# A two-layer decoder on eight cores: buffers per half, places taken as they come free, single late software loads, value steps over two key tiles

## The chip, the cores and the metric

One Trainium2 chip, eight cores, one batch element on each core, no traffic between cores. The metric is the device time of the slowest core in microseconds (us); lower is better.

## The reference

For each of the eight batch elements x is 512 x 256 in float32. Six residual steps follow one another, each on a layer norm of x:

```python
x = x + L0_attn(norm(x))          # 16 heads of 16, rotary positions, causal
x = x + L0_xattn(ctx, norm(x))    # keys and values from ctx, 512 x 512
x = x + L0_ffn(norm(x))           # silu(gate) * up, hidden 768
x = x + L1_attn(norm(x))          # causal, with a position bias per head
x = x + L1_xattn(norm(x), ctx, fside, mask)   # softmax(masked) * fside
x = x + L1_ffn(norm(x))           # weights and activations quantised, gelu, hidden 1024
```

Every attention is softmax(q k^T / 4 + ...) v, then an output projection.

## The kernel before, in words

**Units.** The 512 positions are cut into two halves of 256. One step of the decoder on one half is a unit: unit 2k is step k on the first half, unit 2k+1 on the second. Units 0 and 1 are the rotary attention, 2 and 3 the cross attention, 4 and 5 the gated step, 6 and 7 the biased causal attention, 8 and 9 the weighted (masked) attention, 10 and 11 the ternary step. Unit n needs unit n-2 (the same half, one step earlier). The second half of a causal attention also needs the keys and values of the first; the cross attentions take keys and values from ctx.

**An attention unit.** Layer norm (`stats`, `rstd`, `norm`), transposition (`turn_x`, `take_x`), projections `project` q, k, v in float32. q and k are split into bfloat16 parts (`cast1`, `part1`, `cast2`, `part2`) and SyncE moves the parts into stacked layouts `qs` and `ks` by transfers (`stack`). Then for each of four groups of four heads: a `search` on TensorE (scores by query), the row maximum on VectorE (`max`; in the weighted attention a custom instruction, L1008), its negative turned (`neg`, `turn_neg`, `take_neg`) and moved into rows of `qs` by a transfer (`max_rows`); then for each key tile of 128 keys two `scores` steps on TensorE, two `exp` on ScalarE into `probs`, and a `values` step, in which four matmuls with 32 output partitions each run side by side in the array (`tile_position`). A group ends with `save`, `gather`, `norm_o`; a unit with `turn_o`, `take_o`, `out`, `add`. In the weighted attention the probabilities are multiplied by `gT` between `exp` and `values` (`weigh`, L782, half of the heads on VectorE, half on GpSimd) into `wprobs`. For head groups 1 to 3 of it the row totals come from a second exponential over the search bank on ScalarE (`total`, L859); for group 0 a matmul with `ones_right` (L1301) sums them beside the values. A causal first half has two key tiles, everything else four, so there are 112 value steps.

**What sets the order.** A planner (`Plan`, L160 to L463) runs on the host while the program is built. It holds a cost for each operation and a list of what it depends on, and fills each engine's queue operation by operation: among those of the engine that can start first it takes one within `PATIENCE` of the earliest, by rank (the longest path to the end) less `EAGER` times the start. `HURRY` (L174 to L181) adds an offset to the rank by stage and unit. On the chip each engine runs its queue in that order and waits on semaphores.

**Places.** Search and projection results share a ring of five PSUM banks (`RING`, L54); two banks hold scores (`E_BANKS`, L53), one (`acc`) the value sums. `scores`, `exp`, `probs` (three places, L56), `values` and `save` run in one fixed order over all units (`CELLS`, `pair_before`): unit 7 follows unit 6, unit 8 follows unit 7. `top` and `mrows` have four places in the order of all groups, `o_sum` two, `o_norm`, `oT`, `inv`, `bn`, `mv`, `rstd` one, shared by both halves.

**Loads.** GpSimd issues the loads that convert integers: three for the gated weights one behind another once the keys of unit 1 are stacked (L712 to L717), two for the mask once `out` of unit 0 has run (L720 to L723). SyncE issues all others.

Of the kernel before, what the change touches and what calls it, by code (L numbers as in the profile page):

```python
# [25 lines left out]
P = 128  # L26
# [26 lines left out]
E_BANKS = 2  # L53
RING = 5  # L54
SUMMED_BY_PRODUCT = (0,)
PROBS = 3  # L56
# [61 lines left out]
CELL_NO = {x: i for i, x in enumerate(CELLS)}  # L118
# [18 lines left out]

def last_scores(n):
    return [("scores", *last_cell(n), i) for i in range(2)]


def pair_before(u, i, back):

    k = 2 * u + i - back
    return (*CELLS[k // 2], k % 2)
# [15 lines left out]
class Plan:  # L161
# [5 lines left out]
    PATIENCE = {"act": 0, "dve": 250, "pool": 150, "pe": 0, "sp": 250}  # L167
    EAGER = 5.0
    STAGE = {**dict.fromkeys(("stats", "rstd", "norm", "turn_x", "take_x"), "front"),
             **dict.fromkeys(("search", "max", "total", "neg", "turn_neg", "take_neg", "max_rows"), "search"),  # L170
             **dict.fromkeys(("scores", "exp", "weigh_v", "weigh_p", "values", "save"), "weights"),
             **dict.fromkeys(("gather", "norm_o", "turn_o", "take_o", "out", "add", "residual"), "merge"),
             **dict.fromkeys(("project_v", "take_v"), "v")}
    HURRY = {**{("other", n): v for n, v in {0: 1500, 1: 6700, 2: 1800, 3: -10200, 4: 1800, 5: -300, 6: -2300, 8: -19200, 9: 6800, 11: 8300}.items()},  # L174
              **{("front", n): v for n, v in {1: 72400, 2: 476000, 3: 18900, 4: -35700, 5: -258600, 6: 97400, 8: 2500, 9: 40600, 10: -2800, 11: 139200}.items()},
              **{("merge", n): v for n, v in {0: 61400, 1: -4300, 2: 1800, 5: 96400, 6: -400, 8: 12100, 9: -1000}.items()},
              **{("q", n): v for n, v in {0: 2900, 1: -93200, 2: -53600, 3: 10800, 6: 51700, 7: 27200, 8: 664500, 9: 372400}.items()},
              **{("k", n): v for n, v in {0: 1400, 1: -195400, 2: 9000, 3: -4300, 6: -3000, 7: -5400, 8: 95800, 9: -700}.items()},
              **{("v", n): v for n, v in {0: -5000, 1: -3400, 2: -89400, 3: 18100, 6: -113600, 7: 900, 9: -39900}.items()},
              **{("search", n): v for n, v in {0: -127800, 2: -46100, 6: -200, 7: -900, 8: 2500, 9: 1200}.items()},  # L180
              **{("weights", n): v for n, v in {1: -527200, 2: 700, 3: 200, 6: -2400, 7: -400, 8: -2600, 9: 1600}.items()}}  # L181
    TABLE, SWITCH = {"exp": "exp", "total": "exp", "silu": "silu", "gelu": "gelu"}, 1300

    def __init__(self):
        self.engine, self.cost, self.late, self.deps, self.drain, self.work = {}, {}, {}, {}, {}, {}
        self.describe()
        self.schedule()

    def op(self, name, engine, cost, deps=(), late=None, drain=None, work=0):
# [3 lines left out]
        self.deps[name] = [d for d in deps if d is not None]  # L193
        if drain:
            self.drain[name] = drain

    def describe(self):
        act, dve, pool = (lambda c: 55 + 0.84 * c), (lambda c: 62 + 1.05 * c), (lambda c: 100 + 2.05 * c)
        op = self.op
        op(("load_x", 0), "sp", 500, work=1200)  # L200
        op(("load_qk", 0), "sp", 500, [("load_x", 0)], work=2500)
        op(("load_ident",), "sp", 500, [("load_qk", 0)], work=300)
        op(("load_bias", 0), "sp", 500, [("load_ident",)], work=200)
        op(("load_x", 1), "sp", 500, [("load_bias", 0)], work=1200)
        op(("load_rope", 0), "sp", 600, [("load_x", 1)], work=1300)
        op(("load_vo", 0), "sp", 1050, [("load_rope", 0)], work=2800)
        op(("load_rope", 1), "sp", 600, [("load_vo", 0)], work=1300)
        op(("load_consts",), "sp", 1800, [("load_rope", 1)], work=1500)
        op(("load_ctx",), "sp", 650, [("load_consts",)], work=2500)
        op(("load_qk", 1), "sp", 500, [("load_ctx",), ("stack", 0, "q", 0)], work=2500)  # L210
        op(("load_bias", 1), "sp", 500, [("load_qk", 1)], work=200)
        op(("load_vo", 1), "sp", 1050, [("load_bias", 1), ("stack", 0, "k", 2)], work=2800)
        for a in (2, 3):
            free = [("out", second_half(a - 2)), ("add", second_half(a - 2))]
# [11 lines left out]
        op(("vinit",), "pool", 1000, [("values", *last_cell(second_half(CROSS)))])  # L226
        op(("mask",), "dve", 700, [("load_mask",), ("norm", 3)])
        op(("mask_neg",), "dve", 700, [("load_mask",), ("norm", 3)])
        op(("load_gated",), "pool", 4000, [("stack", 1, "k", 2)], late=12000)
        op(("load_mask",), "pool", 3000, [("out", 0)], late=12000)  # L230
        self.ternary(act, dve, pool)

    def front(self, n):
# [4 lines left out]
        op(("stats", n), "dve", 950, [ready, ("norm", n - 1) if n else None])  # L238
# [14 lines left out]
    def attention(self, n, act, dve, pool):  # L253
# [4 lines left out]
        for x, order in (("q", QUERY_ORDER), ("k", KEY_ORDER)):  # L258
# [19 lines left out]
            if x == "k" and a >= 2:  # L278
                free = last_scores(second_half(a - 2))
# [5 lines left out]
        op(("take_v", n), "dve", dve(512), [("project_v", n)] + ([("values", *last_cell(second_half(a - 2)))] if a >= 2 else []))  # L285
        stacked = [("slopes", n)] + [("stack", m, x, part) for part in range(3) for x, ms in (("q", [n]), ("k", key_units(n))) for m in ms]
        for g in range(G):
            no = GROUP_NO[n, g]
            old = GROUPS[no - 4] if no >= 4 else None
            chunks = search_chunks(n)  # L290
            for i, (qt, keys, heads) in enumerate(chunks):
# [3 lines left out]
                   + ([("neg", *old)] if old else [])  # L295
# [3 lines left out]
            op(("neg", n, g), "dve", 275, [("max", n, g, i) for i in range(len(chunks))] + ([("turn_neg", *old)] if old else []))  # L299
# [3 lines left out]
            for kt in key_tiles(n):  # L303
                u = CELL_NO[n, g, kt]
                width = HALF - first_query(n, kt)
                extra = (200 if width > P else 130) * on_diagonal(n, kt) + 225 * is_weighted(n)
                for i in range(2):
                    op(("scores", n, g, kt, i), "pe", 229 * width / HALF + extra, [("max_rows", n, g)] + ([("mask",)] if is_weighted(n) else [])
                       + ([("exp", *pair_before(u, i, E_BANKS))] if 2 * u + i >= E_BANKS else []))
                    op(("exp", n, g, kt, i), "act", act(2 * width), [("scores", n, g, kt, i)]  # L310
                       + ([("values", *CELLS[u - PROBS])] if u >= PROBS else []))
                ready = [("exp", n, g, kt, i) for i in range(2)]
                if is_weighted(n):
                    old_w = CELLS[u - 2]
                    wait = [("values", *old_w)] if is_weighted(old_w[0]) else []
                    op(("weigh_v", n, g, kt), "dve", 150 + dve(2 * width), [("exp", n, g, kt, 1), ("load_g",)] + wait)
                    op(("weigh_p", n, g, kt), "pool", 200 + pool(2 * width), [("exp", n, g, kt, 0), ("load_g",)] + wait)
                    ready += [("weigh_v", n, g, kt), ("weigh_p", n, g, kt)]
                first = kt == 0
                saved = [("save", *GROUPS[no - 1])] if first and no else [("values", *CELLS[u - 1])] if u else []  # L320
                passes = 2 if is_weighted(n) and not totals_by_act(n, g) else 1
# [1131 lines left out]
```

## Time and profile before

| | us |
|---|---|
| median of 3 runs | 404.88 (403.12 to 406.35) |
| the profiled execution | 404.67 |
| its span on core 7, the slowest | 402.9 |
| spans of the eight cores | 394.7 to 402.9 |

The profile shows core 7. An engine's busy time is a sum over its instructions; matmuls overlap one another, and their ends are modelled.

### The profile page before, as it was taken

The numbers are of one execution on the slowest core, as the hardware profiler recorded it, in microseconds if no ns is written. First come the engines' busy times: TensorE is split into PE (matmuls) and PEld (weight loads), VectorE is DVE, ScalarE is ACT, GpSimd is POOL, SyncE is SP. The second block draws the span as 40 slices with busy tenths as digits, with TensorE's granted clock in tenths as the row PEclk, the third lists the DMA queues.
The fourth block names the chain that finished last, engine by engine and source line by source line (L and its number), as shares of the span: only waits on it lengthen the run. The fifth ranks groups of instructions, "written<-read, shape, count | busy, mean of one in ns | idle before, by whom it ended". The sixth has DMA issues, their size and how long they took to land.

```text
span 402.9 us, 7206 instructions; the slowest of 8 cores (394.7 to 402.9 us)
## 1 busy us (share of the span) xinstructions
PE 340.6 (85%) x2618; PEld 198.5 (49%) x2618; DVE 285.7 (71%) x638; ACT 226.7 (56%) x494; POOL 97.1 (24%) x94
## 2 busy tenths in 40 slices
PE   1933698599999999989995989999999999996574
PEld 0722454366455444568784655554454434452343
DVE  4584638174599697341532787997999999999585
ACT  1232155355657868743350364476789889983442
POOL 1473031230001000012420120020154557565000
PEclk9985899599999999999999888999999999999859
DMA  7389949595215300224699493005006000000001
GB/s 195 87 105 146 147 61 230 85 113 83 28 20 157 42 4 2 89 69 118 85 116 153 147 119 31 2 10 74 3 2 80 2 1 3 3 2 0 0 0 54
DMA packets 33382, 26.88 MB, mean 67 GB/s; under 512 B 3882, under 2 KB 31786, under 8 KB 33322
## 3 DMA queue, kind: packets, MB, share of 16 engines
q1 hardware_dynamic: 30964, 23.81, 37.0%
q0 software_dynamic: 2384, 2.62, 3.9%
q8 instruction: 21, 0.34, 0.4%
q14 instruction: 13, 0.11, 0.1%
HBM read 14.95 MB, written 0.52 MB: 38 GB/s over the span
## 4 chain that ended last, share of the span: by engine, by line
PE 41%; DVE 24%; DMA 14%; ACT 8%; issue 6%; SPq 4%; POOL 2%; ACTq 0%; DVEq 0%; POOLq 0%
DMA ks<-parts_k 8%; PE e L1265 8%; PE acc L1304 7%; PE bank L1237 6%; PE bank L1205 6%; DVE bank L1008 5%; DVE top L1011 5%; SPq L629 4%; DVE wprobs L782 3%; PE bank L1322 3%; ACT probs L849 3%; DMA qs<-parts_q 3%; PE bank L1335 2%; ACT bank L859 2%; DMA ident<-in_ident 2%
## 5 line engine op out<-in xcount | busy, mean ns | idle before, releaser
L849 ACT ACTIVATE probs<-e 128x512 f32<-128x512 f32 x224 | 118.1, 565 | 37.3 <-PE e L1268 16.3
L1011 DVE TENSOR_REDUCE top<-bank 128x1 f32<-128x512 f32 (+3 forms) x152 | 90.4, 653 | 26.3 <-PE bank L1241 19.7
L1265 PE MATMUL e<-qs,ks 101*128 101x256 bf16 x448 | 82.0, 272 | 8.3 <-DMA qs<-mrows 6.2
L1237 PE MATMUL bank<-ks,qs 98*128 98x512 bf16 (+3 forms) x256 | 72.8, 354 | 19.0 <-DMA qs<-in_slopes 12.7
L1265 PEld LDWEIGHTS e<-qs,ks 101*128 101x128 bf16 x448 | 35.3, 99 | 52.0 <-ACT probs L849 21.3
L782 POOL TENSOR_TENSOR wprobs<-probs,gT 128x512 f32<-128x512 f32 x32 | 44.4, 1398 | 52.3 <-ACT probs L849 28.5
L1304 PE MATMUL acc<-probs,v 128*32 128x256 f32 (+1 forms) x640 | 49.2, 379 | 0.2 <-ACT probs L849 0.2
L1237 PEld LDWEIGHTS bank<-ks,qs 98*128 98x128 bf16 x256 | 24.3, 102 | 48.9 <-issue 26.1
L1008 DVE CUSTOM_DVE_ANT_0 bank<-bank,mneg 128x512 f32<-128x512 f32 x64 | 42.6, 711 | 2.6 <-PE bank L1237 2.5
L732 POOL TENSOR_SCALAR veps<-mv 128x2 f32<-128x2 f32 x12 | 3.0, 253 | 142.7 <-DVE mv L942 142.7
L859 ACT ACTIVATE bank<-bank,top 128x512 f32<-128x512 f32 x48 | 31.8, 669 | 1.2 <-DVE top L1008 1.2
L782 DVE TENSOR_TENSOR wprobs<-probs,gT 128x512 f32<-128x512 f32 x32 | 30.5, 975 | 0.4 <-PE acc L1302 0.2
L1205 PE MATMUL bank<-xnT,weights 128*128 128x256 f32 x96 | 24.7, 409 | 2.8 <-ACT xnT L796 2.5
L1270 PE MATMUL e<-maskT,mats 128*128 128x512 bf16 x64 | 24.3, 380 | 0.0
L1302 PE MATMUL acc<-wprobs,v 128*32 128x256 f32 x256 | 20.3, 388 | 3.8 <-DVE wprobs L782 3.2
L1241 PE MATMUL bank<-mats 128*128 128x128 bf16 (+2 forms) x88 | 23.3, 265 | 0.0
L838 ACT ACTIVATE mrows<-bank 12x256 bf16<-12x256 bf16 x32 | 11.6, 364 | 19.9 <-PE bank L1248 19.7
L1205 PEld LDWEIGHTS bank<-xnT,weights 128*128 128x128 f32 x96 | 18.9, 203 | 7.6 <-issue 2.5
L830 ACT ACTIVATE parts_k<-f_k 128x512 bf16<-128x512 f32 x16 | 10.1, 632 | 20.4 <-DMA ks<-parts_k 16.4
L1304 PEld LDWEIGHTS acc<-probs,v 128*32 128x32 f32 x640 | 13.0, 109 | 17.4 <-issue 16.4
L754 POOL TENSOR_TENSOR f_k<-f_k,parts_k 128x512 f32<-128x512 f32 x8 | 9.7, 1211 | 45.5 <-ACT parts_k L830 45.5
L796 ACT ACTIVATE xnT<-bank 128x512 f32<-128x512 f32 x10 | 5.9, 597 | 24.0 <-PE bank L1188 23.9
(122 smaller groups left out, 512.7 us busy)
## 6 DMA issues: line engine op xcount, KB each, us to landing
qs<-parts_q SPq DMA_DIRECT2D x48, 128.0 KB, 5.0
ks<-parts_k SPq DMA_DIRECT2D x48, 128.0 KB, 6.2
weights<-in_w_attn SPq DMA_DIRECT2D x8, 512.0 KB, 6.1
ffn_area<-in_w SPq DMA_DIRECT2D x2, 1024.0 KB, 7.7
bias_row<-in_b_attn SPq DMA_DIRECT2D x4, 256.0 KB, 8.4
gT<-in_gT SPq DMA_DIRECT2D x1, 1024.0 KB, 5.3
ffn_area<-in_w_down POOLq DMA_DIRECT2D x1, 768.0 KB, 19.0
x<-in_x SPq DMA_DIRECT2D x2, 256.0 KB, 5.0
```

The source lines that it names most:

```text
L782: ops.tensor_tensor(self.wprobs[:, u % 2, heads, :], self.probs[:, u % PROBS, heads, :], self.gT[:, kt:kt + 1, self.columns(n)].broadcast_ ...
L849: nc.scalar.activation(self.probs[:, u % PROBS, 2 * i:2 * i + 2, q0:], self.e[(2 * u + i) % E_BANKS][:, :, q0:], ACT.Exp, scale=ISCALE).th ...
L859: nc.scalar.activation(bank[:], bank[:], ACT.Exp, bias=least, scale=-1.0, accum_out=self.total[:, half_of(n), g, qt, h:h + 1]).then_inc(do ...
L1008: ins = nc.vector.tensor_tensor_reduce(bank[:], bank[:], self.mneg[:, TH * half_of(n) + qt, :], -ISCALE, HIGHEST, ALU.add, ALU.min, out)
L1011: ins = nc.vector.tensor_reduce(out, bank[:, 0:keys * len(heads)].rearrange("p (h c) -> p h c", c=keys), AX.X, ALU.max)
L1205: ins = mm(bank[:, o * HALF:(o + 1) * HALF], self.weights[:, slot, m, f, o * P:(o + 1) * P], src[:, f, :], start=f == 0, stop=f == F - 1)
L1237: ins = mm(bank[:, k * keys:(k + 1) * keys], self.qs[0:K_SEARCH, half_of(n), h, qt * P:(qt + 1) * P], self.ks[0:K_SEARCH, attention_of(n) ...
L1241: ins = mm(corner, self.diag, self.tri_qk[:, None, :].broadcast_to([P, len(heads), P]), start=False, stop=True, skip_group_check=len(heads ...
L1265: ins = mm(e[:, hh, q0:], self.ks[0:K_ALL, attention_of(n) % 2, h, kt * P:(kt + 1) * P], self.qs[0:K_ALL, half_of(n), h, q0:], start=hh == ...
L1270: ins = mm(e[:], self.diag_mask, self.maskT[:, kt:kt + 1, self.columns(n)].broadcast_to([P, 2, HALF]), start=False, stop=True, skip_group_ ...
L1302: ins = mm(out, vh, self.wprobs[:, u % 2, hh, :], start=first and not summed, stop=last, tile_position=at)
L1304: ins = mm(out, vh, self.probs[:, u % PROBS, hh, q0:], start=first, stop=last, tile_position=at)
```

## The change

The planner keeps four kinds of places (three banks for search and projection, three for scores, two for value sums, six for probabilities), and an operation takes whichever of its kind comes free first. The fixed order over all units is replaced by an order within a unit (`after`). `top` and `mrows` get eight places, `o_sum` four, `bn`, `mv`, `veps`, `rstd`, `o_norm` and `oT` one for each half, `inv` eight. `weigh` writes in place, and the sums by product become a step of their own (`sums`) that runs before the weighing of its key tiles. A value step covers two key tiles. The planner is told that going into and out of the tiled form of matmul costs 90 and 145 ns (`ENTER`, `LEAVE`). The five software loads are issued one at a time, each when the one before has landed, the first when the queries of unit 2 are stacked. `HURRY` is empty, `PATIENCE` and `EAGER` have other values, some transfers other estimated times. To make room, `gT` lies where the rotary tables and `turned` were, and `w1` and `w2` where the gated weights and `xparts` were.

```diff
-E_BANKS = 2
-RING = 5
+BANKS, E_BANKS, ACCS = 3, 3, 2
-PROBS = 3
+PROBS = 6
...
-    PATIENCE = {"act": 0, "dve": 250, "pool": 150, "pe": 0, "sp": 250}
-    EAGER = 5.0
+    PATIENCE = {"act": 50, "dve": 0, "pool": 0, "pe": 0, "sp": 50}
+    EAGER = 2.0
...
-    HURRY = {**{("other", n): v for n, v in {0: 1500, 1: 6700, 2: 1800, 3: -10200, 4: 1800, 5: -300, 6: -2300, 8: -19200, 9: 6800, 11: 8300}.items()},
...
+    HURRY = {}
+    TILED, ENTER, LEAVE = ("values", "sums"), 90, 145
...
-        op(("load_gated",), "pool", 4000, [("stack", 1, "k", 2)], late=12000)
-        op(("load_mask",), "pool", 3000, [("out", 0)], late=12000)
+        op(("load_gated", 0), "pool", 1200, [("stack", 2, "q", 2)], work=4500)
+        op(("load_gated", 1), "pool", 1200, [("load_gated", 0)], work=4500)
+        op(("load_gated", 2), "pool", 1200, [("load_gated", 1)], work=6000)
+        op(("load_mask", 0), "pool", 1200, [("load_gated", 2)], work=4500)
+        op(("load_mask", 1), "pool", 1200, [("load_mask", 0)], work=4500)
...
+            for j, kts in enumerate(key_pairs(n)):
+                prev = ("values", n, g, j - 1) if j else ("values", n, g - 1, len(key_pairs(n)) - 1) if g else None
+                ready = [("exp", n, g, kt, i) for kt in kts for i in range(2)]
+                if summed:
+                    op(("sums", n, g, j), "pe", 880, ready, late=250, drain=("save", n, g) if j == 0 else None, room="acc", after=prev)
...
-        self.bank, self.banks, self.before_in_bank = {}, [[] for _ in range(RING)], {}
+        rooms = {kind: [[] for _ in range(n)] for kind, n in (("bank", BANKS), ("e", E_BANKS), ("acc", ACCS), ("probs", PROBS))}
...
+                if self.engine[name] == "pe" and (name[0] in self.TILED) != tiled:
+                    starts[name] += self.LEAVE if tiled else self.ENTER
...
-        ops.tensor_tensor(self.wprobs[:, u % 2, heads, :], self.probs[:, u % PROBS, heads, :],
-                                      self.gT[:, kt:kt + 1, self.columns(n)].broadcast_to([P, k, HALF]), ALU.mult).then_inc(done, 1)
+        if not totals_by_act(n, g):
+            if self.unmet(eng, "sums", n, g, kt // 2):
+                eng.wait_ge(*self.ended("sums", n, g, kt // 2))
+        e = self.probs_of(n, g, kt)[:, heads, :]
+        ops.tensor_tensor(e, e, self.gT[:, kt:kt + 1, self.columns(n)].broadcast_to([P, heads.stop - heads.start, HALF]), ALU.mult).then_inc(done, 1)
...
+                for kt in key_pairs(n)[j]:
+                    q0 = first_query(n, kt)
+                    for hh in range(HG):
+                        ins = mm(self.acc_of(n, g)[32 * hh:32 * hh + 32, q0:HALF], self.v[:, attention_of(n) % 2, kt, HG * g + hh, :],
+                                 self.probs_of(n, g, kt)[:, hh, q0:], start=kt == 0 and not summed, stop=kt == key_tiles(n)[-1], tile_position=(0, 32 * hh))
```

## Rows read from the trace of the kernel before

**Rows 1.** The page, busy time of TensorE and VectorE over the whole span.

```profile
PE 340.6 (85%) x2618; PEld 198.5 (49%) x2618; DVE 285.7 (71%) x638; ACT 226.7 (56%) x494; POOL 97.1 (24%) x94
```

**Rows 2.** Windows: length, busy us of PE, PEld, DVE, ACT, POOL; clock, DMA share, GB/s.

```profile
50.00:118.00 68.00, 61.12 (x500) 35.12 (x500) 38.52 (x89) 35.48 (x79) 10.87 (x12) 0.92 0.59 90
118.00:176.00 58.00, 56.26 (x495) 26.53 (x493) 42.26 (x95) 44.15 (x88) 3.44 (x6) 1.00 0.24 57
176.00:221.00 45.00, 40.15 (x259) 34.48 (x257) 16.21 (x32) 13.80 (x27) 11.36 (x13) 1.00 0.81 112
221.00:280.00 59.00, 55.43 (x459) 32.95 (x463) 49.51 (x98) 31.83 (x71) 5.78 (x6) 0.91 0.45 69
280.00:366.00 86.00, 82.49 (x674) 38.89 (x673) 82.93 (x204) 76.39 (x192) 46.01 (x36) 1.00 0.08 11
```

**Rows 3.** Waits of TensorE on transfers: us in total, times, longest.

```profile
PE bank L1237 <- DMA qs<-in_slopes: 12.7, 1, 12.7
...
PE bank L1237 <- DMA ks<-parts_k: 4.4, 1, 4.4
```

**Rows 4.** Timeline of TensorE, cross attention (start, us, instruction): a value step between scores.

```profile
152.09 0.39 PE L1265 MATMUL e<-qs,ks 101*128 101x256 bf16 x2
152.41 0.64 PE L1304 MATMUL acc<-probs,v 128*32 128x256 f32 x8
152.98 0.39 PE L1265 MATMUL e<-qs,ks 101*128 101x256 bf16 x2
153.21 0.38 PE L1237 MATMUL bank<-ks,qs 98*128 98x512 bf16 x1
```

**Rows 5.** Timeline of TensorE, weighted attention: two tiled steps back to back.

```profile
296.03 0.66 PE L1301 MATMUL acc<-probs,ones_right 128*32 128x256 f32 x8
296.49 0.64 PE L1302 MATMUL acc<-wprobs,v 128*32 128x256 f32 x8
297.06 0.39 PE L1265 MATMUL e<-qs,ks 101*128 101x256 bf16 x2
```

**Rows 6.** Groups by line, value matmuls: count, busy us, mean ns, idle before.

```profile
L1304 PE MATMUL acc<-probs,v 128*32 128x256 f32 (+1 forms) x640 | 49.2, 379 | 0.2 <-ACT probs L849 0.2
...
L1302 PE MATMUL acc<-wprobs,v 128*32 128x256 f32 x256 | 20.3, 388 | 3.8 <-DVE wprobs L782 3.2 <-POOL wprobs L782 0.5
```

**Rows 7.** Timeline of TensorE at 74 us, with the idle time before it.

```profile
74.07 0.61 PE L1265 MATMUL e<-qs,ks 101*128 101x256 bf16 x2 [5.09 <-DMA qs<-mrows]
```

**Rows 8.** Timeline of SyncE's queue, 59 to 67 us.

```profile
59.37 6.39 SPq L629 DMA_DIRECT2D ks<-parts_k  x5
65.80 0.77 SPq L629 DMA_DIRECT2D qs<-mrows  x1
```

**Rows 9.** Timeline of GpSimd: the last of the three gated loads.

```profile
55.51 0.85 POOL L717 DMA_DIRECT2D ffn_area<-in_w_down  x1
```

**Rows 10.** DMA issues, two of the software loads: KB, us to landing.

```profile
ffn_area<-in_w_down POOLq DMA_DIRECT2D x1, 768.0 KB, 19.0
...
wg<-in_w_gate POOLq DMA_DIRECT2D x1, 384.0 KB, 8.3
```

**Rows 11.** Timeline of VectorE: add of unit 6, first search of unit 8.

```profile
260.48 0.69 DVE L1061 TENSOR_TENSOR x<-bank,x 128x512 f32<-128x512 f32 x1
...
279.62 0.70 DVE L1008 CUSTOM_DVE_ANT_0 bank<-bank,mneg 128x512 f32<-128x512 f32 x1 [0.94 <-PE bank L1237]
```

**Rows 12.** Groups by line: exponentials, weighing, maxima and totals of the weighted attention.

```profile
L849 ACT ACTIVATE probs<-e 128x512 f32<-128x512 f32 x224 | 118.1, 565 | 37.3 <-PE e L1268 16.3 <-PE e L1265 15.0 <-PE e L1270 3.5
...
L782 POOL TENSOR_TENSOR wprobs<-probs,gT 128x512 f32<-128x512 f32 x32 | 44.4, 1398 | 52.3 <-ACT probs L849 28.5 <-PE acc L1302 23.8
L1008 DVE CUSTOM_DVE_ANT_0 bank<-bank,mneg 128x512 f32<-128x512 f32 x64 | 42.6, 711 | 2.6 <-PE bank L1237 2.5
...
L859 ACT ACTIVATE bank<-bank,top 128x512 f32<-128x512 f32 x48 | 31.8, 669 | 1.2 <-DVE top L1008 1.2
L782 DVE TENSOR_TENSOR wprobs<-probs,gT 128x512 f32<-128x512 f32 x32 | 30.5, 975 | 0.4 <-PE acc L1302 0.2 <-ACT probs L849 0.2
```

More of the change, by code:

```diff
@@ L185, in __init__, with op @@
         self.engine, self.cost, self.late, self.deps, self.drain, self.work = {}, {}, {}, {}, {}, {}
+        self.after, self.room = {}, {}
         self.describe()
         self.schedule()
-    def op(self, name, engine, cost, deps=(), late=None, drain=None, work=0):
+    def op(self, name, engine, cost, deps=(), late=None, drain=None, work=0, room="bank", after=None):
         self.engine[name], self.cost[name] = engine, cost
@@ L298, in attention @@
                     op(("total", n, g, i), "act", 662, [("max", n, g, i)])
-            op(("neg", n, g), "dve", 275, [("max", n, g, i) for i in range(len(chunks))] + ([("turn_neg", *old)] if old else []))
+            op(("neg", n, g), "dve", 280, [("max", n, g, i) for i in range(len(chunks))])
             op(("turn_neg", n, g), "pe", 209, [("neg", n, g)], drain=("take_neg", n, g))
@@ L325, in attention @@
-            op(("gather", n, g), "pe", 300, [("save", n, g)], drain=("norm_o", n, g))
-            prev = before(ATT_UNITS, n)
-            op(("norm_o", n, g), "dve", 445, [("gather", n, g)] + ([("total", n, g, i) for i in range(len(chunks))] if totals_by_act(n, g) else []) + ([("turn_o", prev)] if prev is not None else []) + ([("norm_o", *GROUPS[no - 1])] if no else []))
+                    op(("scores", n, g, kt, i), "pe", 229 * width / HALF + extra, [("max_rows", n, g)] + ([("mask",)] if is_weighted(n) else []),
+                       drain=("exp", n, g, kt, i), room="e", after=("scores", n, g, kt, 0) if i else prev and ("scores", *prev, 1))
@@ new lines, in attention @@
+                    op(("exp", n, g, kt, i), "act", act(2 * width), [("scores", n, g, kt, i)],
+                       drain=None if i else ("values", n, g, kt // 2), room="probs", after=("exp", n, g, kt, 0) if i else prev and ("exp", *prev, 1))
+            summed = is_weighted(n) and not totals_by_act(n, g)
+            for kt in key_tiles(n) if is_weighted(n) else ():
+                for i, name, eng, cost in ((1, "weigh_v", "dve", 280 + dve(2 * HALF)), (0, "weigh_p", "pool", 300 + pool(2 * HALF))):
+                    op((name, n, g, kt), eng, cost, [("exp", n, g, kt, i), ("load_g",)] + ([("sums", n, g, kt // 2)] if summed else []))
@@ new lines, in attention @@
+            for j, kts in enumerate(key_pairs(n)):
[3 more added lines that the diff above has]
+                    op(("sums", n, g, j), "pe", 880, ready, late=250, drain=("save", n, g) if j == 0 else None, room="acc", after=prev)
+                if is_weighted(n):
+                    ready = [(kind, n, g, kt) for kind in ("weigh_v", "weigh_p") for kt in kts] + ([("vinit",)] if summed else [])
+                op(("values", n, g, j), "pe", sum(4 * (HALF - first_query(n, kt)) / 2.4 for kt in kts) + 25, ready + [("take_v", m) for m in key_units(n)], late=250,
+                   drain=("save", n, g) if j == 0 and not summed else None, room="acc", after=("sums", n, g, j) if summed else prev)
@@ new lines, in attention @@
+            held, prev = group_before(n, g, 2), before(ATT_UNITS, n, 2)
+            op(("save", n, g), "act", act(256), [("values", n, g, len(key_pairs(n)) - 1)] + ([("gather", *held)] if held else []))
+            op(("gather", n, g), "pe", 274, [("save", n, g)], drain=("norm_o", n, g))
+            op(("norm_o", n, g), "dve", 445, [("gather", n, g)] + ([("total", n, g, i) for i in range(len(chunks))] if totals_by_act(n, g) else []) + ([("turn_o", prev)] if prev is not None else []))
+        prev = before(ATT_UNITS, n, 2)
@@ L378, in schedule @@
                 users.setdefault(d, []).append(name)
+        behind = {}
+        for name, first in self.after.items():
+            behind.setdefault(first, []).append(name)
         rank = {}
@@ L384, in path @@
                 x = stack[-1]
-                rest = [y for y in users.get(x, []) if y not in rank]
+                rest = [y for y in users.get(x, []) + behind.get(x, []) if y not in rank]
                 if rest:
@@ L772, in weigh @@
         n, g, kt = op[1:]
-        u = CELL_NO[n, g, kt]
         if self.unmet(eng, "exp", n, g, kt, heads.start // 2):
```

438 lines of the change are left out of this document (207 added, 231 removed).

## The prediction

> **What bounds the kernel now.** I read the page's busy times first: TensorE shows 340.6 of 402.9 us, VectorE 285.7 [rows 1]. No engine is full over the whole span, so I cut the span into stages [rows 2]. From 50 to 118 us (rotary attention) TensorE shows 61.1 of 68; from 118 to 176 (cross attention) 56.3 of 58; from 176 to 221 (gated step) 40.2 of 45; from 221 to 280 (biased attention) 55.4 of 59. From 280 to 366 (weighted attention) VectorE shows 82.9 of 86, with ScalarE at 76.4. So TensorE's queue sets the pace up to 280, VectorE from there to 366, and behind that stands a tail of 37 us in which one instruction waits for the next. The first 50 us are loads and key and query transfers; the waits of TensorE show 12.7 us there, and 4.4 at the start of the biased attention [rows 3]. One more wait, of 5.1 us, is in the rotary attention, at 74 us [rows 7].
>
> **The change, part by part.**
>
> *Value steps over two key tiles.* A value step comes between matmuls of another array form, and the change of form leaves a gap. Two scores without a change take 0.23 us from start to start (152.98 to 153.21), and the value step begins 0.32 us after the scores ahead of it (152.09 to 152.41), so entering costs 0.09 [rows 4]. From a value step's start to the next scores are 0.57 us [rows 4, 5], but between two tiled steps only 0.46 (296.03 to 296.49) [rows 5], so leaving costs 0.11. Together 0.20 us per step. There are 640 / 8 + 256 / 8 = 112 value steps [rows 6], each of eight matmul records. The change makes them 56, and adds 4 steps of sums (two units, two pairs), 52 fewer changes of form and back. In the weighted attention 32 become 20: 12 x 0.20 = 2.4 us on TensorE, which VectorE hides there; I count nothing. In the cross attention 32 become 16: 3.2 us, in full, since TensorE has 1.7 us of idle time in that stage. In the two causal attentions 48 become 24: 4.8 us, of which I take half, since both stages have idle time (6.9 and 3.6 us [rows 2]) that would take some of it. Sum 5.6 us; bounds 0 and 10.4.
>
> *Late single software loads.* The third gated load is issued at 55.51 [rows 9] and takes 19.0 us [rows 10], so it lands near 74.5. In that time the key transfers of the cross attention are issued (five from 59.37 to 65.76) and one transfer of maxima at 65.80 [rows 8], for which TensorE stands 5.1 us until 74.07 [rows 7]: 8.3 us for 6 KB. The wait ends as the load does. With the loads moved behind the queries of unit 2 (about 105 us, a stage whose successor has a DMA share of 0.24 [rows 2]) I take 4 of the 5.1 us back; the key transfers alone may keep the rest. Bounds 0 and 5.1. The five loads then run one behind another. GpSimd's queue waits for each before it issues the next, with `rstd` of unit 3, `residual` and `rstd` of unit 4 queued behind; the layer norm of unit 3 waits for that. A load took 8.3 us where it was the first of three and 19.0 as the last [rows 10]: five take 42 to 95 us. The first three, needed at 176, are there by 105 + 25 to 57 = 130 to 162; the masks, needed at 280, by 147 to 200. The planner reckons with 1.4 + 4.5 + 0.45 = 6.4 us a load (`FETCH`, the load's `work`, `LANDING`), so GpSimd can be held 2 to 13 us longer than planned at one load. GpSimd is busy 3.4 of 58 us in that stage, and TensorE has unit 2 to work on while unit 3 waits: I take 0, and up to 5 us if that cover is missing.
>
> *Places as they come free, halves apart.* Up to 280 us TensorE's idle time in the stages is 6.9 + 1.7 + 4.9 + 3.6 = 17.1 us [rows 2], of which 5.1 is counted above and 4.4 hangs on the key transfers of unit 6 [rows 3], which are as many as before. 7.6 us are left that a third score bank, a second sum bank, six places for probabilities and the freedom to take unit 7 ahead of unit 6 can fill. I take 4 us, about half; bounds 0 and 12 (all of it, and the 4.4). What is late next is TensorE itself. The doubled `top`, `mrows`, `o_sum`, `o_norm`, `oT`, `inv`, `bn`, `mv` and `rstd` remove waits that are not among the long ones: 0.
>
> *Three search banks instead of five; no hand-set offsets.* A chunk of the weighted search holds its bank for the search (about 0.22 us between starts), the maximum (0.71) and, in 48 of 64 cases, the total (0.67) [rows 12]: 1.6 us at least, 2.7 if ScalarE has two exponentials of 0.565 ahead of it. Three banks then give a chunk every 0.53 to 0.9 us, against 0.71 for the maximum alone. At worst 48 x 0.2 = 10 us, at best nothing, since VectorE can weigh meanwhile. The empty offset table has no row. I take 2 us for both; bounds -5 (the rank alone orders better) and +19 (the rival below).
>
> *Weighing in place.* The product keeps its size: 32 times 0.975 us on VectorE, 32 times 1.398 on GpSimd. GpSimd's 23.8 us of waiting for value steps [rows 12] goes, but it is not on the path. In group 0 the weighing now waits for the sums: four pairs, each 0.46 x 2 on TensorE with the second tile's exponentials (2 x 0.565) ahead, 2 us; 8 us if VectorE has nothing else, but maxima are queued, so 0. The shared memory of `gT`, `w1` and `w2` adds no wait: their old users are past when the loads start.
>
> **Sum.** 404.7 - 5.6 - 4 - 4 + 2 = 393.1 us, from the profiled execution (404.67, with a span of 402.9), which stands 0.2 us from the median of 404.88. I forecast 393.
>
> **The rivals.**
>
> *The halves lose their stagger (slower).* Between the add of unit 6 (260.48) and the first maximum of unit 8 (279.62) are 19.1 us of layer norm, projection, splitting and six transfers [rows 11]. VectorE does maxima of unit 7 in that time and stands only 0.94 us before the first maximum of unit 8. Rank is the longest path to the end, so it prefers the half that is behind. With no offsets unit 7 catches up with unit 6, and the 19.1 us stand bare ahead of the stage that VectorE bounds. It decides from about 8 us of bare time on. Units 0 and 2 have the same crossing. Half of 19.1 at both is 19 us: 393 + 19 = 412. For it: unit 7 has twice the key tiles of unit 6, so its own path is the longer one. Against: in the gated step unit 5 is made to follow unit 4, which keeps the first half ahead in rank.
>
> *TensorE is not the bound (no change).* By matmul busy time the cross attention is TensorE's, but its weight loads show only 26.5 of 58 us, less than ScalarE's 44.2 [rows 2]. If ScalarE and the latency around it set the pace, fewer changes of form and more places bring nothing: 404.7 - 4 + 2 = 403. Against: ScalarE's exponentials wait 37.3 us, nearly all of it for TensorE's scores [rows 12], and scores, values and searches start close behind one another [rows 4]. The Trainium skill (Perfetto Trace Analysis, Identifying the Most-Contended Engine) says this rival in general: matmul busy time is a poor measure, weight load time a better one. By that rule the terms of 5.6 and 4 would be nothing here.
>
> *The halves fill each other (much faster).* VectorE has 9.5 us free from 221 to 280 [rows 2]. If unit 8 moves into that, the stage of 86 us begins as much earlier; and if the rotary stage gives up the rest of its idle time, some 5 us more: 393 - 9.5 - 5 = 378. For it: all orders between units are gone. Against: the chain of 19.1 us [rows 11] stays as long as it is.
>
> *The loads do not clear the way.* If the key transfers alone hold up the maxima at 65.80, the 4 us stay: 397. I keep this within the forecast.
>
> **How the numbers follow.** Forecast with its own range of 384 to 400: 0.46. Much faster (368 to 384): 0.14. No change (400 to 406): 0.18. Stagger lost (405 to 425): 0.22. The range of 374 to 412 leaves out a third of the much faster case (0.05) and the upper half of the slower one (0.11), and some edges. A measurement of this kernel can tell about 1%, 4 us. Faster than 400.8: 0.46 + 0.14 and a little of the third case, 0.62. Slower than 408.9: most of the slower case, 0.18. Between: 0.20.
>
> **What would show it.** After the change, value matmuls stand in runs of 16 records, 0.9 to 1.0 us from start to the next scores; 56 such runs. TensorE's wait for maxima near 70 us is below 1.5 us, and the DMA share there is lower. Gated loads start after the queries of unit 2 and each lands in 8 to 13 us. The weighted stage still takes 83 to 88 us with VectorE over 9 tenths, and begins near 269 instead of 280. The forecast is wrong if VectorE shows a bare stretch of over 8 us ahead of the first L1008, if searches wait for banks in the weighted stage, or if the stage from 118 to 176 keeps its 58 us although its changes of form are halved.

## The result and the profile after

The changed kernel takes 452.2 us (median of 4, 449.1 to 453.3) against 404.0 us (median of 4) for the kernel before on the same chip: a ratio of 1.119, 95% interval 1.114 to 1.124. The forecast was 393, with a range up to 412. It is outside, on the other side of no change. Below, the times of five experiments rest on one to three executions, because in the others one die (four of the eight cores) ran at a lower clock, and the profile of the kernel before has its second die at 0.936 against 0.948 on the first.

The page of the changed kernel, busy times and the row of TensorE's granted clock in 40 slices (the profiled execution took 453.26 us, its span on core 3 is 451.4):

```profile
PE 357.6 (79%) x2618; PEld 212.7 (47%) x2618; DVE 292.8 (65%) x638; ACT 226.6 (50%) x494; POOL 98.4 (22%) x94
...
PEclk9987999996579999999955799976669996689988
```

TensorE's idle time grew from 62.3 us (402.9 - 340.6, [rows 1]) to 93.8 (451.4 - 357.6), by 31.5. Its busy time grew by 17.0 as well, though it has the same 2618 matmuls. Together that is the 48.5 us of the span. Which stretches are bare shows in the windows (columns as in [rows 2]):

```profile
50.00:97.00 47.00, 44.40 (x454) 29.74 (x452) 27.81 (x67) 31.50 (x73) 6.83 (x7) 1.00 0.25 38
97.00:120.00 23.00, 15.21 (x36) 5.28 (x36) 15.76 (x33) 3.07 (x6) 4.71 (x6) 0.67 0.92 162
120.00:178.00 58.00, 55.24 (x485) 28.62 (x484) 38.11 (x85) 40.26 (x85) 2.69 (x5) 0.92 0.23 50
178.00:220.00 42.00, 40.16 (x262) 35.04 (x262) 18.05 (x35) 15.38 (x28) 12.73 (x14) 1.00 0.53 116
220.00:241.00 21.00, 7.98 (x37) 6.00 (x35) 15.58 (x15) 3.48 (x8) 3.16 (x2) 0.68 0.92 134
241.00:306.00 65.00, 56.87 (x498) 36.69 (x499) 37.99 (x93) 32.92 (x75) 4.39 (x6) 0.84 0.14 23
306.00:426.00 120.00, 95.98 (x636) 43.05 (x634) 91.02 (x210) 75.57 (x183) 46.88 (x34) 0.81 0.05 8
```

The rotary stage is quick: full until 97 us. Then TensorE has 36 matmuls in 23 us and 37 in 21 us, with the DMA engines at 0.92 both times. The two halves come to the crossing from one step to the next together, and neither covers the other: the adds of units 0 and 1 are 12.0 us apart (85.3 and 97.3), where they were 35.6 apart before (82.5 and 118.1). In the weighted stage, which VectorE filled before (82.9 of 86 us [rows 2]), no engine is full any more: VectorE shows 91.0 of 120.

VectorE's timeline gives the stages' ends (start, us, instruction; adds of unit 1, 3, 5, 7, the first weighted maximum, the add of unit 9):

```profile
97.29 0.68 DVE L1085 TENSOR_TENSOR x<-bank,x 128x512 f32<-128x512 f32 x1
...
178.35 0.68 DVE L1085 TENSOR_TENSOR x<-bank,x 128x512 f32<-128x512 f32 x1
...
211.98 0.69 DVE L1079 SCALAR_TENSOR_TENSOR x<-bank,x 128x512 f32<-128x512 f32 x1 [4.49 <-PE bank L1363]
...
296.51 0.69 DVE L1085 TENSOR_TENSOR x<-bank,x 128x512 f32<-128x512 f32 x1 [0.57 <-PE bank L1340]
...
306.30 0.70 DVE L1039 CUSTOM_DVE_ANT_0 bank<-bank,mneg 128x512 f32<-128x512 f32 x1 [6.16 <-PE bank L1262]
...
425.31 0.68 DVE L1085 TENSOR_TENSOR x<-bank,x 128x512 f32<-128x512 f32 x1
```

The same six instants in the timelines of the other kernels give the table below (us; each column is a stretch from the instant before it, the last one to the end of the span):

| | to add of unit 1 | to add of unit 3 | to add of unit 5 | to first weighted maximum | to add of unit 9 | to the end |
|---|---|---|---|---|---|---|
| before | 118.1 | 58.5 | 40.5 | 62.5 | 97.9 | 25.4 |
| after | 97.3 | 81.1 | 33.6 | 94.3 | 119.0 | 26.1 |
| before, table empty | 117.4 | 66.9 | 41.6 | 75.3 | 101.7 | 32.8 |
| after, one order | 102.4 | 72.3 | 32.8 | 86.3 | 128.2 | 24.1 |
| after, old table | 111.5 | 73.1 | 41.1 | 83.6 | 115.4 | 26.9 |
| after, banks 4/2/2 | 100.7 | 84.1 | 33.3 | 92.7 | 102.6 | 25.2 |
| after, table of its own | 107.9 | 65.9 | 41.7 | 56.6 | 116.3 | 26.6 |
| the same, banks 4/2/2 | 106.6 | 61.1 | 38.9 | 61.4 | 107.5 | 26.3 |

The 20.8 us that the changed kernel is ahead at the add of unit 1 are gone at the add of unit 3. TensorE's counts show that the crossing takes them: up to 97 us it had run 584 matmuls, on the cores of the kernel before 432 to 480, and up to 118 us 616, before 611 to 653. The gated step gains 6.9 us, and then the changed kernel loses 31.8 us up to the first weighted maximum and 21.1 in the weighted stage.

One cause of the stretch from 220 to 241 us is in VectorE's timeline. VectorE waits for the weights of the ternary step, sums them and quantises all of them, ahead of the maxima of unit 6:

```profile
225.24 2.29 DVE L1112 TENSOR_REDUCE wsum<-ffn_area 128x1 f32<-128x2048 f32 x1 [4.65 <-DMA ffn_area<-in_w]
...
231.47 3.38 DVE L1123 TENSOR_SCALAR ffn_area<-ffn_area,winv 128x2048 f32<-128x2048 f32 x2
234.77 3.31 DVE L1125 TENSOR_SCALAR ffn_area<-ffn_area 128x2048 f32<-128x2048 f32 x2
238.00 2.35 DVE L1127 TENSOR_SCALAR mixed<-ffn_area 128x2048 bf16<-128x2048 f32 x2
...
240.87 1.28 DVE L1042 TENSOR_REDUCE top<-bank 128x4 f32<-128x512 f32 x2
```

TensorE's timeline has the other end of it: the three search banks are full, and the next search stands 7.6 us until a maximum empties one.

```profile
233.58 0.42 PE L1266 MATMUL bank<-mats 128*128 128x256 bf16 x1
241.61 0.61 PE L1262 MATMUL bank<-ks,qs 98*128 98x128 bf16 x4 [7.61 <-DVE top L1042]
```

The groups by line name the waits of the weighted stage (idle before, by releaser):

```profile
L1262 PE MATMUL bank<-ks,qs 98*128 98x512 bf16 (+3 forms) x256 | 90.5, 414 | 32.2 <-DVE top L1042 10.4 <-DMA qs<-in_slopes 10.0 <-ACT bank L892 6.6
...
L1039 DVE CUSTOM_DVE_ANT_0 bank<-bank,mneg 128x512 f32<-128x512 f32 x64 | 43.0, 710 | 18.5 <-PE bank L1262 18.5
...
L892 ACT ACTIVATE bank<-bank,top 128x512 f32<-128x512 f32 x48 | 32.0, 672 | 13.3 <-DVE top L1039 12.6
```

VectorE waited 2.5 us for a filled bank before [rows 12], now 18.5. The searches wait for the maxima and for the totals to empty one.

### The profile page after: what moved, and what is told of

Same layout as the page of the kernel before. It is cut to its first block, busy times and chain, and to the rows that moved or that the text cites. A ratio compares the mean times of both kernels' runs of the same rounds, so it can differ in the third digit from the quotient of the medians.

```text
span 451.4 us, 6999 instructions; the slowest of 8 cores (442.9 to 451.4 us)
## 1 busy us (share of the span) xinstructions
PE 357.6 (79%) x2618; PEld 212.7 (47%) x2618; DVE 292.8 (65%) x638; ACT 226.6 (50%) x494; POOL 98.4 (22%) x94
## 4 chain that ended last, share of the span: by engine, by line
PE 54%; DVE 22%; ACT 9%; issue 6%; DMA 5%; POOL 1%; SPq 1%; POOLq 0%; ACTq 0%; DVEq 0%
PE e L1286 10%; PE acc L1321 9%; PE bank L1262 9%; PE bank L1230 6%; DVE top L1042 5%; DVE probs L819 3%; ACT probs L884 3%; DVE bank L1039 3%; PE bank L1340 2%; PE bank L1363 2%; PE e L1291 2%; PE bank L1354 2%; PE bank L1246 2%; DMA bias_col<-in_b_col 2%; PE e L1289 1%
## 5 line engine op out<-in xcount | busy, mean ns | idle before, releaser
L884 ACT ACTIVATE probs<-e 128x512 f32<-128x512 f32 (+1 forms) x224 | 112.4, 573 | 33.6 <-PE e L1286 9.5
L1262 PE MATMUL bank<-ks,qs 98*128 98x512 bf16 (+3 forms) x256 | 90.5, 414 | 32.2 <-DVE top L1042 10.4
L1286 PE MATMUL e<-qs,ks 101*128 101x256 bf16 (+1 forms) x448 | 83.9, 284 | 2.5 <-DMA qs<-mrows 1.6
L819 POOL TENSOR_TENSOR probs<-probs,late 128x512 f32<-128x512 f32 x32 | 46.0, 1456 | 66.6 <-ACT probs L884 38.8
L1321 PE MATMUL acc<-probs,v 128*32 128x256 f32 (+1 forms) x896 | 56.6, 390 | 2.7 <-DVE probs L819 1.5
L1039 DVE CUSTOM_DVE_ANT_0 bank<-bank,mneg 128x512 f32<-128x512 f32 x64 | 43.0, 710 | 18.5 <-PE bank L1262 18.5
L1321 PEld LDWEIGHTS acc<-probs,v 128*32 128x32 f32 x896 | 26.9, 115 | 26.8 <-issue 11.1
L819 DVE TENSOR_TENSOR probs<-probs,late 128x512 f32<-128x512 f32 x32 | 34.0, 1083 | 8.2 <-PE acc L1299 4.8
L892 ACT ACTIVATE bank<-bank,top 128x512 f32<-128x512 f32 x48 | 32.0, 672 | 13.3 <-DVE top L1039 12.6
L874 ACT ACTIVATE mrows<-bank 12x256 bf16<-12x256 bf16 x32 | 11.7, 365 | 29.2 <-PE bank L1273 29.0
L902 ACT ACTIVATE o_sum<-acc 128x256 f32<-128x256 f32 x32 | 12.2, 391 | 21.5 <-PE acc L1321 20.6
L1068 DVE RECIPROCAL inv<-bank 128x8 f32<-128x8 f32 x26 | 5.3, 202 | 26.9 <-PE bank L1328 26.8
L1213 PE MATMUL bank<-ident,xn 128*128 128x128 f32 x40 | 7.3, 313 | 16.6 <-DVE xn L981 8.9
```

The lines of the kernel that those rows point to most:

```text
L819: ops.tensor_tensor(e, e, self.gT[:, kt:kt + 1, self.columns(n)].broadcast_to([P, heads.stop - heads.start, HALF]), ALU.mult).then_inc(don ...
L884: nc.scalar.activation(self.probs_of(n, g, kt)[:, 2 * i:2 * i + 2, q0:], self.e_of("scores", n, g, kt, i)[:, :, q0:], ACT.Exp, scale=ISCAL ...
L892: nc.scalar.activation(bank[:], bank[:], ACT.Exp, bias=least, scale=-1.0, accum_out=self.total[:, half_of(n), g, qt, h:h + 1]).then_inc(do ...
L902: nc.scalar.activation(self.o_sum[:, half_of(n), g % 2, :], self.acc_of(n, g)[:, 0:HALF], ACT.Copy).then_inc(done, 1)
L1039: ins = nc.vector.tensor_tensor_reduce(bank[:], bank[:], self.mneg[:, TH * half_of(n) + qt, :], -ISCALE, HIGHEST, ALU.add, ALU.min, out)
L1262: ins = mm(bank[:, k * keys:(k + 1) * keys], self.qs[0:K_SEARCH, half_of(n), h, qt * P:(qt + 1) * P], self.ks[0:K_SEARCH, attention_of(n) ...
```

## The experiments

**One part of the change alone: the empty table** (on the kernel before).

```diff
-    HURRY = {**{("other", n): v for n, v in {0: 1500, 1: 6700, 2: 1800, ...
+    HURRY = {}
```

> The kernel before with nothing changed but its table of offsets emptied: every place, bank, value step and load stays as it was. Theory A (the table of offsets held the two halves of the tokens a stage apart, and emptying it is the largest part of the loss): 420 to 440 us, with the add of unit 1 well ahead of 118 us, TensorE little used at 90 to 120 us and again near 220, and the adds of units 6 and 7 less than 20 us apart. Theory B (the places taken as they come free, and three search banks for five, are what costs; the table was fine tuning): 403 to 410 us.

Measured: 439.0 us against 403.7, ratio 1.089 (1.084 to 1.093). Theory B falls: the empty table alone costs 35 us, some three quarters of the loss. But theory A's picture of it is wrong too. The add of unit 1 stands at 117.4 as before, and those of units 6 and 7 are 37.5 us apart in VectorE's timeline:

```profile
276.72 0.69 DVE L1054 TENSOR_TENSOR x<-bank,x 128x512 f32<-128x512 f32 x1
...
314.24 0.69 DVE L1054 TENSOR_TENSOR x<-bank,x 128x512 f32<-128x512 f32 x1 [2.21 <-PE bank L1315]
```

The loss is spread: 8.4 us in the cross stage, 12.8 up to the first weighted maximum, 3.8 in the weighted stage, 7.4 in the tail (table above). The edit moves nothing but the order of the queues, and the order is worse nearly everywhere; the halves don't meet at this crossing. Which of the offsets carry the 35 us no run shows.

**The quantisation kept behind the biased search.**

```diff
-            op(("sum_w", i), "dve", 2250, [("load_w1",)])
+            op(("sum_w", i), "dve", 2250, [("load_w1",), ("neg", 7, G - 1)])
```

> The changed kernel, with the sums and the six quantisations of w1 on VectorE made to wait until the biased search of the second half is through. Theory C (these 21 us of VectorE work ahead of the first biased maximum, at 219 to 240 us, are a loss of their own): 433 to 442 us, TensorE at over 6 of 10 in 220 to 240. Theory A (the halves are together already, so the 20 us come back as a bare stretch elsewhere or fall into the weighted stage): 447 to 456 us.

Measured: 453.8 us (one execution), 452.2 without the edit. Theory C falls: the most conspicuous stall of the profile, taken away, gives nothing back. The trace shows it taken away: on core 3 the first biased maximum comes at 230.6 us instead of 240.9 and TensorE's 7.6 us are gone, but the first weighted maximum stands at 302.8 us, where the eight cores of the changed kernel have it between 302.2 and 306.9.

**One order for all units again.**

```diff
-                prev = CELLS[c - 1] if c and CELLS[c - 1][0] == n else None
+                prev = CELLS[c - 1] if c else None
...
-                prev = ... ("values", n, g - 1, len(key_pairs(n)) - 1) if g else None
+                prev = ... ("values", n, g - 1, len(key_pairs(n)) - 1) if g else last_values(before(ATT_UNITS, n)) if n else None
```

> The changed kernel with one thing put back: scores, exps and value steps of all units run in one fixed order again, a unit's group never ahead of the one before it in the list, whichever half it is of; places, banks, pairs, loads and the empty table stay. Theory B1 (halves that may pass each other drift together): 415 to 435 us, the adds of units 8 and 9 over 15 us apart again and the weighted stage under 108 us. Theory A (the order of searches and projections, set by the table, brings them together): 445 to 455 us.

Measured: 449.9 us, ratio 1.116 (1.111 to 1.122). The adds of units 8 and 9 are 30.6 us apart again, as B1 wanted, but the weighted stage became 128.2 us long and the time stayed within the intervals. With three search banks the free order is not what costs.

**A value step over one key tile again.**

```diff
-    return [tuple(key_tiles(n))[i:i + 2] for i in range(0, len(key_tiles(n)), 2)]
+    return [(kt,) for kt in key_tiles(n)]
...
```

> The changed kernel with each value step covering one key tile again. Prediction's term (52 fewer changes of the array's form, worth 5.6 us where TensorE is the bound): 455 to 459 us. Rival (a pair holds its probabilities longer and its exps come in fours, so that it costs as much as it saves): 448 to 453 us.

Measured: 457.4 and 458.1 us (two executions), 5.5 us above the 452.2 of the pairs. The prediction's term was 5.6. On the page TensorE's busy time rises by 5.8, but the two pages are of cores with clocks of 0.853 and 0.866; the medians of all eight cores, 359.1 and 356.0, differ by 3.1:

```profile
PE 363.4 (80%) x2618; PEld 215.8 (47%) x2618; DVE 297.4 (65%) x638; ACT 227.1 (50%) x494; POOL 102.0 (22%) x94
```

Where the time lies doesn't follow the prediction's sum. As medians of the eight cores, the add of unit 1 comes 1.6 us later with single tiles, and the stretch from there to the add of unit 3, for which 3.2 us were counted, is 0.3 us longer.

**The old table on the new kernel.**

```diff
-    PATIENCE = {"act": 50, "dve": 0, "pool": 0, "pe": 0, "sp": 50}
-    EAGER = 2.0
+    PATIENCE = {"act": 0, "dve": 250, "pool": 150, "pe": 0, "sp": 250}
+    EAGER = 5.0
...
-    HURRY = {}
+    HURRY = {**{("other", n): v for n, v in {0: 1500, 1: 6700, 2: 1800, ...
```

> The changed kernel with the table of offsets of the kernel before put back, with that kernel's patience for each engine and its eagerness; places, banks, pairs, serial loads and the order free between the halves stay. Theory A (the emptied table is most of the loss and the table would serve the new kernel too): 405 to 420 us. Theory A2 (the table fits only the durations and places of the kernel it was made for, so that the change could not have kept it): 435 to 455 us.

Measured: 453.3 us, ratio 1.126 (1.122 to 1.130). A2 holds. The old offsets are no use to the new kernel.

**Banks four, two and two.**

```diff
-BANKS, E_BANKS, ACCS = 3, 3, 2
+BANKS, E_BANKS, ACCS = 4, 2, 2
```

> The changed kernel with its eight banks split as four for searches, two for scores and two accumulators, for three, three and two. Theory D (the three search banks hold the weighted stage back, where VectorE waited 18.5 us in 15 idle stretches for a filled search bank): 435 to 446 us. Rival (the search waits for the maxima ahead of it and not for a bank, so that a fourth bank changes nothing and the lost third scores bank costs a little): 450 to 458 us.

Measured: 441.1 us, ratio 1.097 (1.092 to 1.101), 11 us below the changed kernel (9 by the two ratios). D holds: the weighted stage goes from 119.0 to 102.6 us, and the waits by line show why:

```profile
L1262 PE MATMUL bank<-ks,qs 98*128 98x512 bf16 (+3 forms) x256 | 85.9, 407 | 26.6 <-DMA qs<-in_slopes 9.8 <-DVE top L1042 9.4 <-ACT bank L892 3.2
...
L1039 DVE CUSTOM_DVE_ANT_0 bank<-bank,mneg 128x512 f32<-128x512 f32 x64 | 42.4, 717 | 4.6 <-PE bank L1262 4.5
```

VectorE's wait for a filled bank falls from 18.5 to 4.6 us, TensorE's for totals from 6.6 to 3.2. The 9.4 us for maxima stay; they belong to the crossings (6.5 of them end at 248.7 us, with the first biased maximum).

**Banks four, two, two and one order**, both edits together.

> Both at once: scores, exps and value steps of all units in one fixed order, and banks split four, two and two. With the table still empty, this is nearly the kernel before with an empty table (439 us) plus paired value steps, six places for probabilities and serial loads. Theory E (the 13 us that the changed kernel loses beyond the empty table are the free order of the halves and the split of the banks together): 435 to 442 us. Rival (they come from elsewhere, such as the pairs): 447 to 455 us.

Measured: 431.4 us (429.8 to 432.2, three executions), ratio 1.070 (1.065 to 1.076), below what was expected by either theory. It stands 9.6 us under the free order with the same banks (441.1), and 7.6 us under the kernel before with an empty table. So with four search banks the free order does cost, and what the change has left beside it (pairs, places, loads, and the other values of `PATIENCE` and `EAGER`, which no run separates) is a gain of about 7.6.

**The software loads early and together again.**

```diff
-        op(("load_gated", 1), "pool", 1200, [("load_gated", 0)], work=4500)
-        op(("load_gated", 2), "pool", 1200, [("load_gated", 1)], work=6000)
+        op(("load_gated", 1), "pool", 1200, [("stack", 1, "k", 2)], work=4500)
+        op(("load_gated", 2), "pool", 1200, [("stack", 1, "k", 2)], work=6000)
```

The first load and the two masks are set back likewise.

> The changed kernel with its software loads as before: early and all under way together. Prediction's term (late single loads save 4 us at the wait for maxima near 70 us, if nothing else takes the time): 455 to 458 us, with TensorE's wait for the maxima near 70 us back at 3 us or more. Rival (the saved wait only moves the units closer together, and is given back at the crossings): 450 to 454 us.

Measured: 454.1 us, ratio 1.128 (1.124 to 1.133): 1.9 us above the changed kernel by the medians, 3.7 by the two ratios, with intervals that touch; the spans of the two profiled executions are 451.7 and 451.4 us. The loads are issued at 50.6 to 54 us again, but TensorE's waits for maxima are 2.2 us in all and none lies near 70 us (us in total, times):

```profile
  PE e L1285: 2.2, 3
```

So in the new order the early loads don't hold up a transfer of maxima. The run can't say what the 4 us would have been in the old order.

**A table of its own.** Random changes of the offsets were kept where the planner's own end came earlier, until little more came of it; `PATIENCE` and `EAGER` were varied too. Done for the changed kernel and for its split four, two, two; of the latter:

```diff
-    HURRY = {}
+    HURRY = {**{("other", n): v for n, v in {1: -17500, 2: -74200, 3: -145800, ...
```

> The changed kernel, everything as it is, with a table of offsets searched for it (and with it the patience of each engine), in the place of the empty one. Theory A (the emptied table is most of the loss; a table of its own, not the old one, brings it back): 405 to 420 us, with the weighted stage near 90 us. Rival (the free order and the three search banks keep the halves together whatever the offsets): 435 us or more.

> The same for the changed kernel with its banks split four, two and two: a table of offsets searched for that. Theory A with D (table and search banks are the two losses, and what is left of the change is a gain of a few us): 396 to 406 us. Rival (the pairs, places and free order cost something of their own): 408 us or more.

Measured: 415.9 us, ratio 1.031 (1.026 to 1.037), and 403.3 us, ratio 1.000 (0.994 to 1.007). The table is worth 36 us with three search banks and 38 with four, and the fourth bank another 12.6. In the first the weighted stage is still 116.3 us long, not 90 as theory A wanted. In the second TensorE's busy time is 5.2 us below that of [rows 1]:

```profile
PE 335.4 (83%) x2618; PEld 202.3 (50%) x2618; DVE 290.3 (72%) x638; ACT 229.0 (57%) x494; POOL 98.1 (24%) x94
```

It begins the weighted stage 11.7 us earlier than the kernel before (267.96 against 279.62) and ends it 2.0 us earlier: the lead is given back there, 107.5 against 97.9 us. VectorE is busy 97.0 us in that stage, 90.1 before; the 32 weighings alone take 7.9 us more, 1237 ns each against 975 [rows 12]:

```profile
L826 DVE TENSOR_TENSOR probs<-probs,late 128x512 f32<-128x512 f32 x32 | 38.4, 1237 | 0.0
```

Why they take longer no run shows, and they are not the whole loss: with one order and a table (the next runs) they take 1030 ns, and the stage is still 106.8 us long.

**A control and a last try.** The kernel before with a table searched for it in the same way, and the changed kernel with banks four, two, two, one order and a table for that.

> A control: the kernel before, its table of offsets thrown away and another one searched for it from nothing, in the way in which the tables of the two tuned kernels were found. If the way of searching is as good as whatever gave the old table: 400 to 407 us, and a tuned version of the changed kernel may be held against 404. If it is poorer: 408 us or more, and the re-tuned changed kernel at 403 would hide a gain of the change of as much.

> The changed kernel with banks split four, two and two, scores, exps and value steps of all units in one fixed order, and a table of offsets searched for that. Untuned it stood 7.5 us below the kernel before with an empty table. If that gain survives with a table: 394 to 400 us, below both kernels. If a tuned order hides what pairs and loads bring: 401 to 408 us.

Measured: 413.8 us for the first (one execution) and 404.2 and 405.4 for the second (two), ratio 1.004 (0.994 to 1.013). The searched table is about 10 us poorer on the kernel before than its own. Held against that control, the changed structure with four search banks (403.3) would be a gain of 10 us. This rests on one table each and on one execution, and how far tables differ that look alike to the planner wasn't tried. No version here beats the kernel before.

## Why the prediction was wrong

**The step that failed** is the term "Three search banks instead of five; no hand-set offsets", taken at 2 us for both with +19 as the upper end. Measured apart, the empty table costs 35 us (on the kernel before) and the third scores bank taken from the searches 11 (12.6 with tables; on the changed kernel, three search banks against four, as five were not run). A table of its own and the fourth bank together take back 48.9 us (452.2 to 403.3), as much as was lost (48.2). The text had noted that "the empty offset table has no row", and took that for a small number. But the offsets set every queue of the kernel, and only the price of one mechanism, two bare crossings, stood as the bound. For the banks the worst case of the arithmetic, 10 us, is near the measured one: VectorE stood 18.5 us waiting for a filled bank with three and 4.6 with four, so weighing meanwhile did not hide it.

**Places as they come free, halves apart** was given -4 us. The order free between the halves costs: with four search banks and no table it is 9.6 us slower than one order. With tables there is no difference that can be told (403.3 and 404.2 to 405.4). The gain in the rotary stage (20.8 us at the add of unit 1) is real, but it brings the halves to the next crossing together, and by 118 us it is gone.

**Value steps over two key tiles** were right in what a change of form costs, and the sum agrees: 5.6 us predicted, 5.5 by undoing them, 5.2 in TensorE's busy time of the tuned kernel. That it agrees to 0.1 us is luck in part, since the cross attention, which was to give 3.2 of it, shows 0.3. TensorE's timeline of the changed kernel, cross attention:

```profile
153.62 1.07 PE L1321 MATMUL acc<-probs,v 128*32 128x256 f32 x16
154.63 0.39 PE L1262 MATMUL bank<-ks,qs 98*128 98x512 bf16 x1
```

From 153.62 to 154.63 are 1.01 us for two key tiles, within the 0.9 to 1.0 announced but for 0.01; 0.46 + 0.57 [rows 4, 5] is 1.03. The Trainium skill (TensorEngine Tiling (Array Packing), Key Properties) says that a change of the tiling mode drains TensorE; the gaps of 0.09 and 0.11 us around a value step [rows 4, 5] agree. By the rule of the Trainium skill that the rival "TensorE is not the bound" cites (Perfetto Trace Analysis, Identifying the Most-Contended Engine), the term would have been nothing; the run gave 5.5.

**Late single software loads**, given 4 us, came to between 0 and 4, and their mechanism isn't shown. TensorE's waits for maxima (the scores behind transfers of `mrows`) fell from 6.2 us in all, 5.1 of it the wait at 74.07 [rows 7], to this (us in total, times):

```profile
  PE e L1286: 1.6, 2
```

But with the loads early and together again the wait near 70 us stays away, so in these runs it went with the new order and not with the loads. The loads landed in 5.1 to 7.0 us each, less than the 8 to 13 announced. Two of them in the list of DMA issues (KB, us to landing):

```profile
ffn_area<-in_w_down POOLq DMA_DIRECT2D x1, 768.0 KB, 5.1
...
mixed<-in_w_gate POOLq DMA_DIRECT2D x1, 384.0 KB, 7.0
```

**Weighing in place**, taken at 0, has no run of its own. GpSimd waits 27.8 us for sums, 23.8 for value steps before [rows 12]; VectorE waits 4.8 us for sums, 0.2 for value steps before:

```profile
L819 POOL TENSOR_TENSOR probs<-probs,late 128x512 f32<-128x512 f32 x32 | 46.0, 1456 | 66.6 <-ACT probs L884 38.8 <-PE acc L1299 27.8
...
L819 DVE TENSOR_TENSOR probs<-probs,late 128x512 f32<-128x512 f32 x32 | 34.0, 1083 | 8.2 <-PE acc L1299 4.8 <-ACT probs L884 3.3
```

The product also takes longer than the 0.975 us that the prediction kept: 1.083 us on VectorE, 3.5 us over the 32.

**The rivals.** "The halves lose their stagger" had the right side at 412. Its scene is in the trace after: the adds of units 6 and 7 are 12 us apart (284.2 and 296.5) instead of 34, and VectorE stands 6.16 us ahead of the first weighted maximum instead of 0.94. But two half crossings at 19 us were too little, and the run with the empty table alone shows that 35 us are lost with these adds 37.5 us apart. Of the signs named as refuting, two came: searches that wait for a bank in the weighted stage (6.6 us behind ScalarE's totals), and a stretch from the add of unit 1 to that of unit 3 that didn't shrink (58.5 to 81.1 us). The bare stretch of over 8 us ahead of the first weighted maximum didn't come (6.16).

"The halves fill each other" came about in part: with a table and four search banks the weighted stage begins 11.7 us earlier, of the 9.5 + 5 of that rival, and is then 9.6 us longer.

**The sum as measured**, along one path of runs: 404 + 35.3 (empty table) - 7.6 (pairs, places, loads in one order with four search banks) + 9.6 (order free) + 11.2 (third scores bank taken from the searches) = 452.5, against 452.2. Each run of the path differs from the next in what is named, so the sum has to close, and its closing proves nothing about the parts. Along another path the parts differ: with three search banks one order brings 2.3 us, not 9.6. What stays open is the size of the structure's own gain once both kernels have equally good tables, between 0 (403.3 against 404.0) and 10 us (against 413.8).

## What to carry to other kernels

Here a table of tuned offsets belonged to the durations and places it was made for: whoever changes these should reckon with losing the table's whole worth, here 35 us, and judge the change only with a table of its own; emptying the table in the old kernel prices that in one run. Of the buffer split, the bad end of the arithmetic was the value to take, in a stage with one engine over nine tenths busy. The most conspicuous stall of a profile need not be the loss: moving VectorE's block of work at 219 to 240 us out of the way brought nothing.

## What was not expected of the hardware

Idle time was paid for twice. TensorE's mean granted clock fell from 0.936 (core 7 before) to 0.866 (core 3 after), and in the windows the lowest values stand at the bare stretches: 0.67 where TensorE shows 15.2 of 23 us, 0.68 where it shows 8.0 of 21. These are means of its two levels, 1.2 and 2.4 GHz. The same search matmuls took 414 ns in the mean after, 354 before, 360 in the tuned kernel with four search banks; before:

```profile
L1237 PE MATMUL bank<-ks,qs 98*128 98x512 bf16 (+3 forms) x256 | 72.8, 354 | 19.0 <-DMA qs<-in_slopes 12.7 <-DMA ks<-parts_k 4.4 <-DMA qs<-parts_q 0.6
```

The searches alone took 17.7 us more (90.5 against 72.8), as much as the 17 us by which the busy time grew, beside 31.5 us of idle time. Within the changed kernel too the busy time goes with the clock: core 1, at 0.882, shows 350.4 us, core 7, at 0.864, 358.4.

Software loads issued one at a time landed in 5.1 to 7.0 us, the largest (768 KB) in 5.1. Issued together before, the first of three took 8.3 us and that same largest one 19.0 [rows 10]; issued together again in the changed kernel, the largest took 11.7. Other transfers ran beside them at those times, so how much is due to issuing them together isn't shown.
